# The last two units of a mixture-of-experts pass: plain scatters over gathered residual rows, and a last unit with its own buffers

### What does this kernel compute?

```python
# x: 4 x 512 x 512 = 2048 tokens of 512
x = x + ga * mixer(layernorm(x) * (1 + ca) + sa)      # the residual, stored to out first
h = layernorm(x) * (1 + cb) + sb
logits = h @ w_router.T                               # 2 experts
top_idx, top_weight = argmax(softmax(logits)), max(softmax(logits))
hid = einsum('nd,ehd->enh', h, w_fc)                  # 2048 hidden
a = square(where(hid >= 0, hid, 0.5 * hid))
y = einsum('enh,edh->end', a, w_proj)[top_idx]        # only the chosen expert is computed
out = x + gb * top_weight * y                         # gb: one row of 512 for each of 4 batches
```

### What was edited?

The residual rows of the last two units (five groups, 12 to 16) are gathered from `out` into `own_row`. For these groups `acc` as it stands after the block before the last is scaled by weight and gates, and the residual row is added (`prepare_rows`). The last block's product is scaled on its way out of the bank, added to that (`last_rows`), and stored by an indirect DMA that overwrites (`put_rows`). All gathers are issued ahead of the first scatter-add. In the last block the last unit's activations go to buffers of their own (`ahi_last`, `full_last`, `alo_last`), and its two output products to banks 7 and 4, numbers 3 and 0 of yP.

```diff
...
+        OWN = FIRST[NU - 2]
+        GATES = (0, 1, 2, 3, NSUB - 2, NSUB - 1, 4, 5, 6, 7, 8, 9, 10, 11, 12, 13, 14)
+        gb_row = [old_weights(f"gb_row{n}", GATES.index(n)) for n in range(NSUB)]
+        ahi_last = at("ahi_last", [P, HM, UNITS[NU - 1] * P], F32R, o_last)
+        full_last = at("full_last", [P, HM, UNITS[NU - 1] * P], F32, o_last + DM * 4)
+        alo_last = at("alo_last", [P, HM, UNITS[NU - 1] * P], F32R, o_last + DM * 4)
...
             for b in range(NB):
                 pool.wait_ge(s_x2o[b], 16)
-            def gather_on(unit, rows):
+            def gather_own(n):
+                pool.indirect_dma_start(out=own_row[n - OWN][:, :], out_offset=None, in_=out,
+                                        in_offset=bass.IndirectOffsetOnAxis(ap=sorted_meta[:, n, 1:2].bitcast(I32), axis=0),
+                                        bounds_check=TOK - 1, oob_is_err=False).then_inc(s_own[n - OWN], 16)
+            def unit_begun(unit):
                 pool.wait_ge(s_h[0], unit + 1)
-                for n in rows:
-                    gather_gb(n)
             def add_rows(u):
...
                                             in_=acc[:, n, :], in_offset=None, bounds_check=TOK - 1, oob_is_err=False,
                                             compute_op=ALU.add).then_inc(s_out, 16)
+            def put_rows(u):
+                for n in range(FIRST[u], FIRST[u] + UNITS[u]):
+                    pool.wait_ge(s_or, n + 1)
+                    pool.indirect_dma_start(out=out, out_offset=bass.IndirectOffsetOnAxis(ap=sorted_meta[:, n, 1:2].bitcast(I32), axis=0),
+                                            in_=acc[:, n, :], in_offset=None, bounds_check=TOK - 1,
+                                            oob_is_err=False).then_inc(s_out, 16)
             last = NU * (NHB - 1)
-            gather_on(last - 2, range(0, 4))
-            gather_on(last - 1, range(4, EARLY))
+            unit_begun(last - 2)
+            for n in range(4):
+                gather_gb(n)
+            for n in range(UNITS[NU - 2], NSUB - OWN):
+                pool.memset(own_row[n][:, :], 0.0).then_inc(s_clear, 1)
+            pool.wait_ge(s_clear, NSUB - OWN - UNITS[NU - 2])
+            for n in range(NSUB - 2, NSUB):
+                gather_own(n)
+            unit_begun(last - 1)
+            for n in (NSUB - 2, NSUB - 1, 4, 5):
+                gather_gb(n)
             pool.wait_ge(s_yy, NSUB * (NHB - 1))
-            gather_on(last, range(EARLY, EARLY + 3))
-            gather_on(last + 1, range(EARLY + 3, EARLY + 6))
-            add_rows(0)
-            gather_on(last + 2, range(EARLY + 6, NSUB))
-            for u in range(1, NU):
+            unit_begun(last)
+            for n in range(6, OWN):
+                gather_gb(n)
+            unit_begun(last + 1)
+            for n in range(OWN, NSUB - 2):
+                gather_gb(n)
+                gather_own(n)
+            for n in range(NSUB - OWN):
+                pool.wait_ge(s_own[n], 16)
+            for u in range(NU - 2):
                 add_rows(u)
+            for u in range(NU - 2, NU):
+                put_rows(u)
             pool.wait_ge(s_out, 16 * NSUB)
         @block.scalar
...
                     act.activation(ahi[:, m, 0:w], twice_h[:, m, 0:w], ACT.Square, scale=0.5).then_inc(s_ah[m], 1)
                     act.activation(a_full[:, m, 0:w], twice_h[:, m, 0:w], ACT.Square, scale=0.5).then_inc(s_af[m], 1)
+            def last_job():
+                hb, u = NHB - 1, NU - 1
+                i, w = NU * hb + u, P * UNITS[u]
+                act.wait_ge(s_yy, NSUB * hb)
+                for m in range(HM):
+                    act.wait_ge(s_h[m], i + 1)
+                    act.wait_ge(s_af[m], i)
+                    act.activation(twice_h[:, m, 0:w], hP[(1 + u) % 2][m][:, 0:w], ACT.Relu).then_inc(s_relu[m], 1)
+                for m in range(HM):
+                    act.wait_ge(s_q2[m], i + 1)
+                    act.activation(ahi_last[:, m, :], twice_h[:, m, 0:w], ACT.Square, scale=0.5).then_inc(s_ah[m], 1)
+                    act.activation(full_last[:, m, :], twice_h[:, m, 0:w], ACT.Square, scale=0.5).then_inc(s_af[m], 1)
             def split_half(par, hb, i):
                 act.wait_ge(s_raw[i], 16 * (hb + 1))
                 for c in range(4 * i, 4 * i + 4):
...
             for hb in range(1, NHB - 1):
                 block_of_units(hb % 2, hb)
-            for u in range(NU):
+            for u in range(NU - 1):
                 job(1, NHB - 1, u)
+            last_job()
         @block.tensor
         def _(pe):
...
                         with pe.Else():
                             body(((0, w, 0),))
-            def proj(par, hb, u):
+            def proj(par, hb, u, last=False):
                 i = NU * hb + u
+                bank_of = (3, 0) if last else range(WIDE)
+                ahl = (ahi_last, alo_last) if last else A
                 def body(experts):
                     for m in range(HM):
                         for s in range(UNITS[u]):
+                            if last and m == 0 and s > 0:
+                                pe.wait_ge(s_yu, NSUB * hb + FIRST[u - 1] + s)
                             for n, (ap, wp) in enumerate(PARTS):
-                                mm = pe.matmul(yP[s][:, :], A[ap][:, m, P * s:P * s + P], W[wp][:, par, 4 + 2 * experts[s] + m, :],
+                                mm = pe.matmul(yP[bank_of[s]][:, :], ahl[ap][:, m, P * s:P * s + P], W[wp][:, par, 4 + 2 * experts[s] + m, :],
                                                start=(m == 0 and n == 0), stop=(m == HM - 1 and n == 2))
                             if m == HM - 1:
                                 mm.then_inc(s_yy, 1)
                         if m < HM - 1:
                             mm.then_inc(s_au, 1)
-                wait(pe, s_yu, NSUB * hb + FIRST[u])
+                wait(pe, s_yu, NSUB * hb + FIRST[u - 1 if last else u])
                 for m in range(HM):
                     pe.wait_ge(s_al2[m], i + 1)
                 with pe.If(pick[u] > 0):
...
                 if not last:
                     fc_weights_ready(hb + 1)
                     fc(1 - par, hb + 1, 0)
-                proj(par, hb, NU - 1)
+                proj(par, hb, NU - 1, last)
             pe.wait_ge(s_unit, 2)
             start_row = [pe.value_load(startI[0:1, u:u + 1], min_val=0, max_val=ROWS - P * UNITS[u]) for u in range(NU)]
...
                     dve.tensor_tensor(alo[:, m, 0:w], a_full[:, m, 0:w], ahi[:, m, 0:w].bitcast(F32),
                                       ALU.subtract).then_inc(s_al2[m], 1)
+            def last_low():
+                for m in range(HM):
+                    dve.wait_ge(s_af[m], NU * NHB)
+                    dve.tensor_tensor(alo_last[:, m, :], full_last[:, m, :], ahi_last[:, m, :].bitcast(F32),
+                                      ALU.subtract).then_inc(s_al2[m], 1)
             def accumulate(mode, hb, u):
                 for s in range(UNITS[u]):
                     n = FIRST[u] + s
...
                     else:
                         dve.tensor_tensor(acc[:, n, :], acc[:, n, :], yP[s][:, :], ALU.add).then_inc(s_yu, 1)
-            def finish_rows(u):
+            def finish_rows(u, rows=slice(None)):
                 if u == 0:
                     dve.wait_ge(s_mt, 16 * NU)
-                for n in range(FIRST[u], FIRST[u] + UNITS[u]):
+                for n in range(FIRST[u], FIRST[u] + UNITS[u])[rows]:
                     dve.wait_ge(s_yu, NSUB * (NHB - 1) + n + 1)
                     dve.wait_ge(s_gr[n], 16)
                     dve.scalar_tensor_tensor(acc[:, n, :], acc[:, n, :], sorted_meta[:, n, 0:1], gb_row[n][:, :], ALU.mult,
                                              ALU.mult).then_inc(s_or, 1)
+            prepared = {n: i + 1 for i, n in enumerate((NSUB - 2, NSUB - 1, *range(OWN, NSUB - 2)))}
+            def prepare_rows(rows):
+                for n in rows:
+                    if prepared[n] == 1:
+                        dve.wait_ge(s_mt, 16 * NU)
+                    dve.wait_ge(s_yu, NSUB * (NHB - 2) + n + 1)
+                    dve.wait_ge(s_gr[n], 16)
+                    dve.scalar_tensor_tensor(acc[:, n, :], acc[:, n, :], sorted_meta[:, n, 0:1], gb_row[n][:, :], ALU.mult,
+                                             ALU.mult).then_inc(s_pre[0], 1)
+                for n in rows:
+                    dve.wait_ge(s_pre[0], prepared[n])
+                    dve.wait_ge(s_own[n - OWN], 16)
+                    dve.tensor_tensor(acc[:, n, :], acc[:, n, :], own_row[n - OWN][:, :], ALU.add).then_inc(s_pre[1], 1)
+            def last_rows(u, banks):
+                rows = range(FIRST[u], FIRST[u] + UNITS[u])
+                for n in rows:
+                    dve.wait_ge(s_yy, NSUB * (NHB - 1) + n + 1)
+                    dve.wait_ge(s_pre[1], prepared[n])
```

(38 more changed lines are left out.)

### Where does the old version spend its time?

One profiled execution on the slowest core, in us unless ns is written; L12 is line 12 of the kernel. 1 busy time (PEld: TensorE's weight loads), 2 busy tenths in 40 slices (PEclk: granted clock), 3 DMA queues, 4 the chain that ended last, 5 costly groups with the idle time before them and its releaser, 6 DMA issues.

```text
span 566.0 us, 7661 instructions
## 1 busy us (share of the span) xinstructions
PE 513.0 (91%) x2280; PEld 391.0 (69%) x2280; DVE 346.0 (61%) x724; ACT 264.4 (47%) x524; POOL 145.2 (26%) x161
## 2 busy tenths in 40 slices
PE   7899899997438999999999999999999999999960
PEld 1454355635227788888888889888888888988850
DVE  4588999897768665545454446444554535546780
ACT  2664386846577653443353344344245334432310
POOL 1000013221204330050033033025005203634883
PEclk9899999997868999999999999999999999999995
DMA  8920342220503001222022003002202200143995
GB/s 298 426 96 5 144 150 75 76 76 1 149 1 77 3 2 58 96 75 75 2 76 76 1 13 138 2 1 75 77 1 75 76 1 1 61 111 100 154 122 73
DMA packets 15009, 44.19 MB, mean 78 GB/s; under 512 B 5017, under 2 KB 5017, under 8 KB 11625
## 3 DMA queue, kind: packets, MB, share of 16 engines
q1 hardware_dynamic: 10600, 34.71, 17.5%
q0 software_dynamic: 4352, 8.69, 8.6%
HBM read 34.94 MB, written 8.71 MB: 77 GB/s over the span
## 4 chain that ended last, share of the span: by engine, by line
PE 73%; DVE 13%; ACT 6%; issue 3%; DMA 1%; POOL 1%; ACTq 1%; DVEq 0%; SPq 0%; POOLq 0%
PE bank L1060 33%; PE bank L1034 32%; DVE xc L1166 3%; ACT XSfull L682 2%; PE bank L925 2%; PE bank L884 1%; PE bank L898 1%; PE bank L929 1%; DMA x_in<-x 1%; DVE st L1148 1%; DVE res L1204 1%; POOL out L551 1%; ACT XSfull L686 1%; PE bank L908 1%; PE bank L877 1%
## 5 line engine op out<-in xcount | busy, mean ns | idle before, releaser
L505 POOL TENSOR_TENSOR Wlo<-raw,Whi x56 | 70.6, 1290 | 239.7 <-ACT Whi L807 239.7
L1034 PE MATMUL bank<-XShi,Whi 128*128 x320 | 115.1, 360 | 9.7 <-ACT XShi L783 9.7
L1469 DVE TENSOR_TENSOR acc<-acc,bank 128x512 f32<-128x512 f32 x119 | 81.1, 687 | 62.6 <-PE bank L1060 62.6
L1034 PE MATMUL bank<-XSlo,Whi 128*128 x320 | 115.0, 359 | 0.0
L1034 PE MATMUL bank<-XShi,Wlo 128*128 x320 | 115.0, 359 | 0.0
L1453 DVE TENSOR_TENSOR twice_h<-twice_h,bank 128x512 f32<-128x512 f32 (+2 forms) x80 | 48.3, 607 | 100.5 <-ACT twice_h L792 100.5
L1060 PE MATMUL bank<-Whi,ahi 128*128 128x512 f32 x272 | 106.1, 390 | 2.3 <-DVE alo L1459 2.3
L1060 PE MATMUL bank<-Wlo,ahi 128*128 128x512 f32 x272 | 106.1, 390 | 0.0
L1060 PE MATMUL bank<-Whi,alo 128*128 128x512 f32 x272 | 106.0, 390 | 0.0
L801 ACT ACTIVATE ahi<-twice_h 128x512 fp32r<-128x512 f32 (+2 forms) x80 | 45.4, 568 | 122.5 <-PE bank L1060 122.5
L792 ACT ACTIVATE twice_h<-bank 128x512 f32<-128x512 f32 (+2 forms) x80 | 42.4, 530 | 90.2 <-PE bank L1034 80.8
(11 more groups left out here) (169 smaller groups left out, 539.8 us busy)
## 6 DMA issues: line engine op xcount, KB each, us to landing
raw<-wffn SPq DMA_DIRECT2D x16, 1024.0 KB, 5.2
wm<-wmod SPq DMA_DIRECT2D x6, 1024.0 KB, 13.1
out<-res SPq DMA_DIRECT2D x4, 1024.0 KB, 4.5
x_in<-x SPq DMA_DIRECT2D x3, 1024.0 KB, 12.9
ga_bc<-ga_rows SPq DMA_DIRECT2D x4, 256.0 KB, 3.7
x<-x SPq DMA_DIRECT2D x1, 1024.0 KB, 5.1
bc<-router_rows_scaled SPq DMA_DIRECT2D x4, 256.0 KB, 3.5
wx_sb<-wx SPq DMA_DIRECT2D x1, 514.0 KB, 8.7
```

The lines of the kernel that those rows point to most:

```text
L505: pool.tensor_tensor(Wlo[:, hb % 2, c, :], raw[:, c, :], Whi[:, hb % 2, c, :].bitcast(F32), ALU.subtract).then_inc(s_wlo, 1)
L1034: mm = pe.matmul(hP[(par + u) % 2][m][:, c0:c1], W[wp][:, par, 2 * e + k // 2, o:o + P], XS[xp][:, k, bass.ds(start_row[u] + c0, c1 - c0)] ...
L1469: dve.tensor_tensor(acc[:, n, :], acc[:, n, :], yP[s][:, :], ALU.add).then_inc(s_yu, 1)
```

### How long did it take before?

| what | value |
|---|---|
| median of 3 runs | 567.5 us (566.24 to 568.49) |
| the profiled execution: its time, its span | 567.73 us, 566.0 us |
| mean granted TensorE clock | 0.962 |
| busy: PE, DVE, ACT, POOL | 513.0, 346.0, 264.4, 145.2 us |
| chain that ended last, by engine | PE 73%, DVE 13%, ACT 6%, issue 3%, POOL 1% |
| last matmul begins | 548.45 us |

### What was predicted before the run?

The prediction took GpSimd's queue to set the end; gather costs cancelled, and plain scatters (1.8 to 3.0), fewer waits (1.5), landing (1.2) and backlog (1) summed to 5.5 to 6.7 us, giving 561.8 us, range 559.0 to 565.8.

### Did it help?

The edit hardly moved the run time (-0.39%).

The changed kernel took 565.0 us (median of 8 runs, 564.62 to 566.16), the kernel before 567.6 us in 8 runs (566.24 to 568.49). The ratio is 0.9961, with a 95% interval of 0.9946 to 0.9977: 2.6 us shorter, where 5.7 us were forecast. The profiled execution took 565.70 us with a span of 564.0 us (before 567.73 and 566.0). The ratio of the first experiment leaves out one of its five executions, a slow one of 1833 us.

What follows compares the result with a forecast made beforehand.

Steps and rivals of the forecast that it cites:

- GpSimd's queue sets the end: At the end GpSimd's scatter-adds run back to back, 1.55 us each and 0.31 between, with VectorE's last rows ready earlier.
- the gain is in the five plain scatters: Last five scatters: plain ones replace scatter-adds, saving 1.8 us in all, or 3.0 us if as short as a gather.
- the larger of its two sizes: Last five scatters: 3.0 us saved if a plain scatter is as short as a gather; the smaller size was 1.8 us.
- the rival that the forecast named: GpSimd's scatters: the bounds check, not the add, causes the 1.55 us; no gain, about 567 us; no separate chance given.
- the gains in landing and backlog: After GpSimd's end: landing falls from 5.5 towards 4.3 us, 1.2 us; less transfer backlog, an estimated 1 us.
- a later queue finds its rows ready: GpSimd's scatter queue: starting later, it no longer waits on VectorE in places, an estimated 1.5 us gained.
- 4.0 us lost: Start of GpSimd's scatters: with all twelve gathers first, the first scatter-add moves from 520.13 to 524.1.
- 4.0 us back: Between scatter-adds: the three gathers from 527.99 on go, 3 x 1.32 us.
- these cancel: GpSimd's queue: 4.0 us lost before the first scatter-add equals 4.0 us regained from three gathers between scatter-adds.
- the 1.0 us for the backlog: After GpSimd's end: a transfer that reads nothing at its target leaves less backlog, an estimated 1 us.
- the last row would be ready near 550: VectorE's end: despite ten more operations of 0.7 us, its last row is ready before GpSimd asks near 552.

Runs made afterwards that it cites:

- the first experiment: The changed kernel, but the last five groups' scaled product stays in its bank, so VectorE's last add reads one SBUF operand: 563.0 us, ratio 0.9915 to the kernel before.

### Why the forecast of 5.7 us became 2.6 us

The main cause: the change put new adds of VectorE, which read both operands from SBUF, beside the last two scatter-adds of GpSimd, and GpSimd's work on these two took 2.95 and 2.21 us in place of 1.56. That is 2.0 us of the 3.1 that were missing. With the product left in its bank of PSUM, so that the add reads only one operand from SBUF, both took 1.56 us again, and the kernel 563.0 us in place of 565.0. The Trainium skill, in GPSIMD Engine Reference, section 1 (Specifications), says that GpSimd shares its SBUF interfaces with VectorE and meets contention when a VectorE instruction has two SBUF inputs; the trace agrees, with these 2.95 and 2.21 us, and shows it for GpSimd's work on a DMA.

Point by point:

- That GpSimd's queue sets the end was right. After the change it ran without a gap from 525.5 to 557.1. Giving the last unit its own buffers and banks shortened nothing: with that part taken back alone the kernel took 564.4 us against 565.0, intervals overlapping, and GpSimd's queue again had no gap; its end came 1.75 us earlier, by the same two scatter-adds, which then took 1.79 and 1.56 us.
- That the gain is in the five plain scatters was right, and the larger of its two sizes held: 0.98 to 1.04 us each against 1.56, 3.0 us for the five with their gaps (9.3 to 6.2 us). With the add put back into them alone the kernel took 569.5 us. This also settles the rival that the forecast named, that the bounds check and not the add makes a scatter-add long: the plain scatters have the check too and take 0.98 us, and a gather with it takes 1.0 against 0.95 us. (The price of that rival, about 567 us, was not the sum of the forecast's own terms: they leave 565.6 us with the gains in landing and backlog, 567.8 without.)
- The step that failed is "a later queue finds its rows ready, where it now waits on VectorE in places: an estimated 1.5 us". The waits did go, but the twelve scatter-adds that remain, with their waits, went from 24.5 to 25.4 us, 0.9 more and not 1.5 less. There were only 0.7 us of waits to win: among these twelve, behind the first, GpSimd waited once for VectorE, 1.02 us in place of the usual 0.30. And the twelve kept GpSimd for 21.8 us in place of 20.2, all but a few hundredths of it in the last two. The reason stood in the trace before: there too a scatter-add took 1.97 to 2.03 us when it began under a VectorE operation with two operands from SBUF (L1477, which scales finished rows), and the forecast took 1.55 us for all and counted VectorE's ten new operations only as time on VectorE. Before the change:

```profile
538.78 2.73 DVE L1477 SCALAR_TENSOR_TENSOR acc<-acc,sorted_meta,gb_row 128x512 f32<-128x512 f32 x4
545.49 2.07 DVE L1477 SCALAR_TENSOR_TENSOR acc<-acc,sorted_meta,gb_row 128x512 f32<-128x512 f32 x3
...
540.30 1.97 POOL L551 DMA_INDIRECT out<-acc,sorted_meta  x1 [1.02 <-DVE acc L1477]
...
546.31 2.03 POOL L551 DMA_INDIRECT out<-acc,sorted_meta  x1 [0.30 <-DVE acc L1477]
...
550.50 1.82 POOL L551 DMA_INDIRECT out<-acc,sorted_meta  x1 [0.30 <-DVE acc L1477]
```

- "4.0 us lost" at the start, where all gathers now come first, and "4.0 us back" from the three gathers that lay between scatter-adds, "these cancel", missed as well: the three gathers gave back 4.0 us, but the way to the first scatter-add grew by 5.5 us, since the twelve gathers took 16.2 us to issue in place of 15.0 (two of them, begun under VectorE operations with two operands from SBUF, 1.43 and 1.39 us in place of 0.95), and the last one's landing was waited for until 4.5 us after its issue. This step cost less than it seems: with three residual gathers left out the first scatter-add began 5.2 us earlier, and only 1.0 us of it reached the last ones, because GpSimd then waited for VectorE's rows.
- The tail from GpSimd's end to the last transfer fell by 1.7 us (from 3.0 to 1.3), where 2.2 us were summed from the landing and the backlog; the 1.0 us for the backlog were taken from no row.
- That the last row would be ready near 550 was right (549.2). GpSimd asked for it at 556.2, not near 552.

What stays open: ScalarE waits 3.9 us near 517.7 in the changed kernel, and the trace names no engine of this core for it. It isn't there in the kernel before, nor with the three late residual gathers left out, and it came twice when these gathers were issued one after the other. That ties it to these gathers; by what way wasn't tried. It lies off the path in the changed kernel, since GpSimd finds all its rows ready.

### What carries over to other kernels?

Where GpSimd's indirect DMAs set the end, an operation that is moved to VectorE is not free because VectorE has time: see whether both of its operands come from SBUF, and what GpSimd begins beside it; a product that is in PSUM anyway is best added from there. A scatter that overwrites, with the old rows gathered early, beats a scatter that adds, as long as the gathers fit ahead of the first scatter. And in a queue without gaps a delay of one piece moves the end: here the 2.0 us lost in two scatter-adds were 2.0 us of the kernel's time, while 5.2 us won ahead of a wait were worth 1.0.

### What did the runs show of the hardware?

A plain scatter of 128 rows of 2 KB kept GpSimd for 0.98 us, one that adds for 1.56, wherever VectorE didn't hold it. The transfers differ more: the busy time by stretch of the changed kernel shows 135 GB/s with all DMA engines busy while scatter-adds run, and 285 GB/s at a share of 0.80 while plain scatters run.

```profile
535.00:545.00 10.00, 10.00 (x57) 8.73 (x56) 10.00 (x19) 3.38 (x9) 8.30 (x6) 1.00 1.01 135
553.00:555.00 2.00, 0.00 (x0) 0.00 (x0) 0.00 (x0) 0.00 (x0) 1.39 (x3) 0.50 0.80 285
```

A scatter-add that began under a VectorE instruction with two operands from SBUF ended about 1.43 us after that instruction: before the change the one that began at 550.50 ended at 552.32, and the instruction at 550.89; with the last unit's own buffers and banks taken back it was 1.43 us too. Where several such instructions follow each other, it was at times held by more than one. In the changed kernel the three adds from 544.75 to 546.64 held one scatter-add to 1.44 us after the third, though it began under the first; with three residual gathers fewer, one that began at 545.97, under the second of such three, ended 1.46 us after the second (546.20, two thirds of the group). Why a row of adds lets GpSimd in between at one time and not at another, no run here tells.
